# Two PSUM banks instead of three for the tails' ring, two instead of one for the tiles' down products, while tails and tiles run together

## The chip, the cores and the metric

The kernel runs on one core of one Trainium2 chip. The metric is device microseconds (us) from the start to the end of one execution. The engines run their own instruction streams in order and wait for each other through semaphores: PE (TensorE, matrix products into PSUM), ACT (ScalarE), DVE (VectorE), POOL (GpSimd) and SP (which issues most of the transfers). PSUM has eight banks here, numbered 0 to 7; each holds 512 fp32 values per partition.

## The reference, cut to what matters

Four layers run one after the other on x of 4 x 2048 tokens with 256 channels. Each is added to its input, after a layer norm:

```python
x = x + attention(layernorm(x))   # delta rule, 16 heads
x = x + ffn(layernorm(x))         # 32 experts, 8 per token, plus one shared expert
x = x + state(layernorm(x))       # scan over time, 16 states
x = x + quant(layernorm(x))       # rows and weights rounded to FP6, 256x256 product
```

```python
# the routed experts
g = einsum('th,eih->eti', x, expert_gate)
u = einsum('th,eih->eti', x, expert_up)
outs = einsum('eti,ehi->eth', silu(g) * u, expert_down)   # the "down product"
final = (outs of the 8 chosen experts * topk_w).sum(1)
# the state layer
delta = softplus(x @ W_delta.T + b_delta).mean(-1)
h = exp(delta * A) * h + delta * (x @ B.T)                # scan over the tokens
y = h @ C.T + D * x
# the quantizing layer
out = dequant(quant(x)) @ dequant(quant(weight)).T + bias
```

## The kernel before, in words

The 8192 tokens are worked in 16 blocks of 512 (128 tokens of each batch row). The program has three stages. In the first the blocks go through attention and the routing; each token's row is scattered to the lists of its 8 experts in memory. In the second the experts' lists are read back in **tiles** of at most 256 rows (some are halves of 128), 320 in all, in two halves: the tiles of the first 11 blocks, then those of the last 5. In the third each block has its **tail**: its 8 expert rows per token are gathered and added up (`combine`, DVE), then come the state layer and the quantizing layer. The tails of the first blocks need only the first half's tiles, so tails 0 to 8 run beside the tiles of the second half. The last six tails run alone, and so, but for the first steps of its `combine`, does tail 9, for which no tile is left.

**A tile** is worked in slots. Slot t holds, on PE in this order, `up_tile(t)` (gate and up products into one bank "GU", L712), `down_tile(t-3)` (the down product into a bank "YT", L720) and `turn_tile(t+2)` (the transposed rows of a later tile into bank "T", L699). On ACT the same slot holds `tile_gate(t)` (silu, L1333), `tile_out(t-3)` (empties YT, scaled by the routing weight, L1340) and `tile_in(t+2)` (empties T, L1138, or L1324 for a half tile). DVE multiplies gate and up (`tile_step`, L2053) and finds the routing weights for two tiles at a time (L2036 to L2045, in every second slot).

**A tail i** takes banks on PE in this order, with one slot of tiles between most steps: `quant_turns(i-1)` takes QT0 and QT1 (L444, transposes of the quantized rows xq of the block before); slot; `skips(i)` and `outputs(i)` take Y0 and Y1 (L829, L838); slot; `quant_rows(i-1, 0)` takes QO0 (L809 for the bias, then L818); slot; `quant_rows(i-1, 1)` takes QO1; slot; `delta_turns(i+1)` takes XT30 and XT31 (L444, transposes of the normalized rows xa of the block after); slot; `deltas(i+1)` takes DP0 and DP1 (L778) and `inputs(i+1)` takes MB (L786); slot; `means(i+1)` finishes MB (L797); three slots. These are 11 banks a tail, and 9 slots.

Who empties them: ACT copies QT0, QT1 out (`quantT`, L1138) and XT30, XT31 (`xT`, L1138), and takes DP0, DP1 through Abs and Relu (L1391, L1393) into a softplus of Exp and Ln with table loads between (L1395 to L1401). DVE adds Y0, Y1 and later QO0, QO1 to the block's rows (`add`, L2142, four per tail), and empties MB in `scan` (L2130).

DVE's order in a tail is: `combine` of two quarters of block i+1; the adds of Y0 and Y1; the statistics for the norms of block i (`stats_quant`) and i+1 (`stats_tail`, L1466); the adds of QO0 and QO1 of block i-1; `tail_rows(i+1)` (`off_tail`, L1473); `quant_rows(i)` (the FP6 rounding, L1479 to L1531); `scan(i+1)`; two more quarters of `combine`. The slots' DVE work lies between. ACT makes `xa` for block i+1 (L1114) after `off_tail`, behind one slot's work.

**The banks.** A bank is taken by `into` on PE. A list of banks is used in turn, and PE waits in its program order until the bank's user before has been emptied. Every engine works its own instructions in order, so whatever stands behind that wait on PE waits too.

```python
bank, use = ring.take(name, i, tile_banks.get(name, banks))
if use:
    pe.wait_ge(s_xe[bank], use)
```

The names "T", "GU" and "YT" find their banks in `tile_banks`; all other names use `banks`. Before the change `banks` is (0, 1, 2) in the first two stages and while tails and tiles run together, and all eight banks once the tiles are done (after tail 9's steps on PE, `if i == FIRST - 2`). While the tiles run alone `tile_banks` is `ALONE_BANKS`, after that `TILE_BANKS`.

Of the kernel before, what the change touches and what calls it, by code (L numbers as in the profile page):

```python
# [27 lines left out]
LOG_EXP = "natural_log_exp_and_others"  # L28

TILE_BANKS = {"T": (3,), "GU": (4, 5, 6), "YT": (7,)}  # L30
ALONE_BANKS = {"T": (3, 0), "GU": (4, 5, 6, 1), "YT": (7, 2)}
LAG, LEAD = 3, 2
EARLY = 16
# [62 lines left out]
def network_kernel(nc, x, wproj, wo, wdelta, wb_state, wgate, wc_state, wshared, wexp, wquant, sel,  # L96
                   ident, heads, mean, drow, brow, gbrow, convw, onorm, alog, bdelta, lower, out):
    T = x.shape[1]
# [57 lines left out]
    with ExitStack() as ctx:  # L156
# [265 lines left out]
        def _(pe):  # L422
# [13 lines left out]

            banks, tile_banks = (0, 1, 2), TILE_BANKS

# [153 lines left out]
            def tables(h):  # L592
                bank = into("CN", h)
                done(pe.matmul(ps[:, bank, 0:E], ones_all[:], macc[:, NC, :], start=True, stop=True), bank)
                if h:
                    slots(2)
                pe.wait_ge(s_tabf, h + 1)
                bank = into("TB", h)
                done(pe.transpose(ps[0:8, bank, 0:P], tab_f[:].rearrange("p w q -> p (w q)"), identity[:]), bank)
                pe.wait_ge(s_diag, h + 1)  # L600
                bank = into("BC", h)
                done(pe.matmul(ps[:, bank, 0:NQ * P], ones_all[:], diag[:].rearrange("p q n -> p (q n)"),
                               start=True, stop=True), bank)
# [120 lines left out]
            def slots(n):  # L724
                for _ in range(n):
                    t = next(tiles, None)
                    if t is None:
                        return
                    if t < NT:
                        up_tile(t)  # L730
                    if t >= LAG:
                        down_tile(t - LAG)
                    if t + LEAD < NT:
                        turn_tile(t + LEAD)
# [28 lines left out]
            tables(1)  # L763
            tile_banks = ALONE_BANKS
            slots(NTH[0] - EARLY)
            tile_banks = TILE_BANKS

            def delta_turns(i):
                pe.wait_ge(s_xn["tail"], i + 1)
# [92 lines left out]
            for i in range(NB):  # L862
# [20 lines left out]
                if i == FIRST - 2:  # L883
                    slots(NT)
                    banks = tuple(range(8))
# [1382 lines left out]
```

## Time and profile before

| what | us |
|---|---|
| median of 3 timed runs | 3207.68 (3204.53 to 3213.57) |
| the profiled execution, whole | 3208.47 |
| its span, first to last instruction | 3206.3 |
| stage of attention and routing | 0 to about 1636 |
| tiles alone | about 1636 to 2440 |
| tails beside tiles | about 2440 to 2960 |
| tails alone | about 2960 to 3206 |

Start times in the rows below are us from the span's start. A busy share is an average over a stage: which engine sets the pace is read from who waits for whom.

### The profile page before, as it was taken

To read this page: it belongs to the slowest core of one execution; us is meant where nothing else is said; L and a number is where in the kernel's file an instruction comes from. 1 tells how busy PE (TensorE), PEld (TensorE's weight loads), DVE (VectorE), ACT (ScalarE), POOL (GpSimd) and SP (SyncE) were. 2 spreads that over 40 slices of the span, in tenths; PEclk is the share of its full clock that TensorE was granted. 3 is DMA by queue.
4 is the path that set the end of the run, shared out by engine and by line. 5 is a ranking of instruction groups with operands and counts; after the bars stand their busy time and mean duration, and the time that the engine had idled before them with its cause. 6 is when DMAs were issued, how large, how long until landed. Compare 5 with 4: busy or idle time off the path is not lost. (4 is left out here: it accounts for less than half of the span.)

```text
span 3206.3 us, 109358 instructions
## 1 busy us (share of the span) xinstructions
PE 2577.6 (80%) x45968; PEld 1921.9 (60%) x45968; DVE 2125.4 (66%) x5160; ACT 1595.0 (50%) x2896; POOL 1114.5 (35%) x1092
## 2 busy tenths in 40 slices
PE   4578888788888877887688888888888889897666
PEld 2355555555555555555567777777776667665443
DVE  4788988888988888987334222222324668777996
ACT  5455555555545554643134444444445666655442
POOL 0000333333333333333325666666654323333000
PEclk8778888888888787887679999999999999998877
DMA  2000122221222221231137887887769667673521
GB/s 63 15 4 10 62 70 71 70 70 57 70 75 73 70 68 46 73 123 68 66 120 234 257 257 247 256 251 242 237 224 372 229 230 265 213 275 115 218 102 27
DMA packets 191580, 448.61 MB, mean 140 GB/s; under 512 B 34035, under 2 KB 83701, under 8 KB 182773
## 3 DMA queue, kind: packets, MB, share of 16 engines
q1 hardware_dynamic: 129652, 284.26, 28.1%
q0 software_dynamic: 52224, 148.97, 12.2%
q10 hardware_dynamic: 9216, 8.39, 0.9%
q8 instruction: 366, 6.00, 0.8%
q14 instruction: 122, 0.99, 0.1%
HBM read 266.07 MB, written 175.42 MB: 138 GB/s over the span
## 5 line engine op out<-in xcount | busy, mean ns | idle before, releaser
L1041 POOL DMA_INDIRECT scr_xs<-xn_r,idx x512 | 533.9, 1043 | 1186.0 <-PE ps L473 455.2
L1068 POOL DMA_INDIRECT scr_ys<-y,idx_t x576 | 580.4, 1008 | 661.4 <-ACT sg L1333 342.7
L712 PE MATMUL ps<-xT,wr 128*128 128x256 f32 (+1 forms) x2560 | 586.0, 374 | 89.2 <-issue 84.2
L2053 DVE TENSOR_TENSOR h<-sg,ps 128x256 f32<-128x256 f32 x320 | 125.0, 393 | 659.4 <-ACT sg L1333 541.3
L712 PEld LDWEIGHTS ps<-xT,wr 128*128 128x128 f32 x2560 | 449.5, 197 | 157.8 <-issue 110.9
L720 PE MATMUL ps<-wr,h 128*128 128x256 f32 x1152 | 315.1, 393 | 56.7 <-ACT y L1340 56.0
L1340 ACT ACTIVATE y<-ps,of_row 128x256 f32<-128x256 f32 x576 | 245.5, 475 | 129.0 <-PE ps L720 74.5
L1333 ACT ACTIVATE sg<-ps 128x256 f32<-128x256 f32 x320 | 117.2, 366 | 329.1 <-remote 156.6
L720 PEld LDWEIGHTS ps<-wr,h 128*128 128x128 f32 x1152 | 221.1, 198 | 91.7 <-issue 62.7
L527 PE MATMUL ps<-sq,w_proj 128*128 128x512 f32 x512 | 259.9, 646 | 5.3 <-issue 2.6
L1680 DVE TENSOR_TENSOR tu<-tu,tmp 128x60 f32<-128x60 f32 (+14 forms) x480 | 242.6, 505 | 16.5
L1677 DVE TENSOR_TENSOR tmp<-tu 128x60 f32<-128x60 f32 (+14 forms) x480 | 241.4, 503 | 13.4
L1138 ACT ACTIVATE xT<-ps 128x512 f32<-128x512 f32 x320 | 191.1, 604 | 97.5 <-remote 36.7
L457 PE MATMUL ps<-nq,kne 32*32 32x64 f32 x8192 | 180.0, 250 | 72.4 <-issue 29.9
L457 PEld LDWEIGHTS ps<-nq,kne 32*32 32x32 f32 x8192 | 161.6, 129 | 91.0 <-issue 61.5
L1601 DVE SCALAR_TENSOR_TENSOR conv<-raw,conv_w,conv 128x512 f32<-128x512 f32 x288 | 194.8, 745 | 17.0 <-ACT raw L1179 17.0
L699 PE MATMUL ps<-identity,xt 128*128 128x128 f32 x1152 | 183.8, 279 | 19.0 <-DMA xt<-scr_xs 14.4
L487 PEld LDWEIGHTS ps<-r_sb,tt 32*32 32x32 f32 x8192 | 131.4, 144 | 100.5 <-issue 57.9
L699 PEld LDWEIGHTS ps<-identity,xt 128*128 128x128 f32 x1152 | 149.3, 144 | 56.8 <-DMA xt<-scr_xs 18.1
L487 PE MATMUL ps<-r_sb,tt 32*32 32x16 f32 x8192 | 143.0, 205 | 49.6 <-DVE r_sb L1694 29.0
L567 PE MATMUL ps<-xT,w_shared 128*128 128x512 f32 x256 | 158.6, 753 | 21.5 <-DVE h_s L1827 19.7
L473 PEld LDWEIGHTS ps<-s_sb,nq 32*32 32x32 f32 x8192 | 104.9, 125 | 114.0 <-issue 113.1
(268 smaller groups left out, 4251.3 us busy)
## 6 DMA issues: line engine op xcount, KB each, us to landing
wr<-in_wexp SPq DMA_DIRECT2D x224, 384.0 KB
xt<-scr_xs SPq DMA_DIRECT2D x256, 280.0 KB
yg<-scr_ys SPq DMA_DIRECT2D x64, 1024.0 KB
scr_ys<-y,idx_t POOLq DMA_INDIRECT x576
scr_xs<-zeros SPq DMA_DIRECT2D x64, 140.0 KB
xt<-scr_xs SPq DMA_DIRECT2D x64, 140.0 KB
x_in<-in_x SPq DMA_DIRECT2D x64, 128.0 KB
x_res<-in_x SPq DMA_DIRECT2D x64, 128.0 KB, 2.6
```

The lines of the kernel that those rows point to most:

```text
L457: last = pe.matmul(ps[quad(q), AP + g, b * 128 + e * 64:b * 128 + e * 64 + 64], kne[quad(q), e, g, at], nq[quad(q), i % 2, :, g, at], star ...
L487: last = pe.matmul(ps[quad(q), RU, D + u * HD:D + (u + 1) * HD], tt[quad(q), c // 2, :, (c % 2) * H + u], r_sb[quad(q), u * HD:(u + 1) * H ...
L527: last = pe.matmul(ps[:, bank, :], w_proj[:, k, w, g * P:(g + 1) * P], xT[:, k, :], start=k == 0, stop=k == G - 1)
L699: last = pe.transpose(ps[:, bank, k * TILE + r * P:k * TILE + (r + 1) * P], xt[:, t % NX, r, k * P:(k + 1) * P], identity[:])
L712: last = pe.matmul(ps[:, bank, half * TILE:half * TILE + wide], wr[:, w % NW, at:at + EI], xT2[:, t % NH, k, 0:wide], start=k == 0, stop=k ...
L720: last = pe.matmul(ps[:, bank, r * D:(r + 1) * D], h2[:, t % NH, r * P:(r + 1) * P], wr[:, weights_of[t] % NW, 2 * G * EI:], start=True, s ...
L1041: nc.gpsimd.indirect_dma_start(xs[int(i >= FIRST)][:, :], bass.IndirectOffsetOnAxis(idx[:, i % NR, c, k:k + 1], 0), xn_r[:, i % NR, c, :], ...
L1068: nc.gpsimd.indirect_dma_start(ys[int(t >= NTH[0])][:, :], bass.IndirectOffsetOnAxis(idx_t[:, t % NRT, r:r + 1], 0), y2[:, t % NY, r, :], ...
L1340: last = nc.scalar.activation(y2[:, t % NY, r, :], ps[:, bank, r * D:(r + 1) * D], ACT.Copy, scale=of_row[:, t % NRT, r, 1:2])
L1601: last = V.scalar_tensor_tensor(dst, raw[:, n, :, k:k + TB], conv_w[:, n // G, n % G, k:k + 1], dst, ALU.mult, ALU.add)
L1677: sT.did(V.tensor_tensor(part, tu[:, :, j + 1:, j:j + 1].broadcast_to([P, 2, rows, j]), tu[:, :, j:j + 1, 0:j].broadcast_to([P, 2, rows, j ...
L1680: sT.did(V.tensor_tensor(tu[:, :, j + 1:, 0:j], tu[:, :, j + 1:, 0:j], part, ALU.add))
```

## The change

While tails and tiles run together, the tails' ring has the banks 0 and 1, and the down products take banks 7 and 2 in turn. Nothing else differs; no instruction is added, removed or moved. The stages before and after keep their banks.

```diff
 TILE_BANKS = {"T": (3,), "GU": (4, 5, 6), "YT": (7,)}
+BESIDE_BANKS = {"T": (3,), "GU": (4, 5, 6), "YT": (7, 2)}
 ALONE_BANKS = {"T": (3, 0), "GU": (4, 5, 6, 1), "YT": (7, 2)}
...
             tile_banks = ALONE_BANKS
             slots(NTH[0] - EARLY)
-            tile_banks = TILE_BANKS
+            banks, tile_banks = (0, 1), BESIDE_BANKS
```

## Rows read from the trace of the kernel before

**Rows 1.** By stage: length; busy PE, PEld, DVE, ACT, POOL; clock; DMA share; GB/s.
```profile
1636.00:2440.00 804.00, 691.57 (x3554) 590.58 (x3553) 218.16 (x852) 359.10 (x883) 464.20 (x482) 0.96 0.78 245
2440.00:2960.00 520.00, 450.07 (x2712) 350.06 (x2710) 364.10 (x826) 327.10 (x635) 185.51 (x166) 0.93 0.66 235
2960.00:3206.30 246.30, 160.89 (x928) 100.29 (x928) 212.72 (x377) 99.65 (x163) 1.81 (x2) 0.78 0.33 117
```

**Rows 2.** Groups by line, 2440 to 2960: busy, mean ns | idle before, releasers.
```profile
L720 PE MATMUL ps<-wr,h 128*128 128x256 f32 x332 | 96.6, 410 | 55.2 <-ACT y L1340 55.2
...
L699 PE MATMUL ps<-identity,xt 128*128 128x128 f32 x316 | 53.3, 287 | 2.0 <-DMA xt<-scr_xs 2.0
```

**Rows 3.** Timeline of PE, 2600 to 2650: start, length, instruction, [idle before <-releaser].
```profile
2611.94 1.12 PE L809 MATMUL ps<-bias_row,ones_all 1*128 1x512 f32 x2
...
2625.15 1.09 PE L444 MATMUL ps<-identity,xa 128*128 128x128 f32 x8 [1.97 <-ACT xa L1114]
...
2632.21 0.67 PE L786 MATMUL ps<-xT,w_bs 128*32 128x128 f32 x16
2632.80 1.99 PE L712 MATMUL ps<-xT,wr 128*128 128x256 f32 x8
2639.47 2.05 PE L720 MATMUL ps<-wr,h 128*128 128x256 f32 x4 [4.67 <-ACT y L1340]
2641.31 0.63 PE L699 MATMUL ps<-identity,xt 128*128 128x128 f32 x2
```

**Rows 4.** Timeline of ACT, the same stretch.
```profile
2623.02 2.07 ACT L1114 ACTIVATE xa<-x,off_tail,std_tail 128x256 f32<-128x256 f32 x4 [1.58 <-issue]
...
2631.24 0.68 ACT L1393 ACTIVATE sq<-ps,b_delta 128x512 f32<-128x512 f32 x1
...
2638.86 0.47 ACT L1340 ACTIVATE y<-ps,of_row 128x256 f32<-128x256 f32 x1
2639.21 0.60 ACT L1138 ACTIVATE xT<-ps 128x512 f32<-128x512 f32 x1
```

**Rows 5.** Timeline of DVE, the same stretch.
```profile
2612.91 1.28 DVE L2142 TENSOR_TENSOR x<-x,ps 128x512 f32<-128x512 f32 x2
...
2621.02 0.69 DVE L2142 TENSOR_TENSOR x<-x,ps 128x512 f32<-128x512 f32 x1 [2.64 <-PE ps L818]
...
2639.06 0.42 DVE L2053 TENSOR_TENSOR h<-sg,ps 128x256 f32<-128x256 f32 x1 [8.21 <-ACT sg L1333]
```

**Rows 6.** Timeline of PE in tails 1, 8 and 9.
```profile
2561.66 1.12 PE L809 MATMUL ps<-bias_row,ones_all 1*128 1x512 f32 x2
...
2573.51 1.09 PE L444 MATMUL ps<-identity,xa 128*128 128x128 f32 x8 [0.61 <-ACT xa L1114]
...
2918.66 1.12 PE L809 MATMUL ps<-bias_row,ones_all 1*128 1x512 f32 x2
...
2931.48 1.64 PE L444 MATMUL ps<-identity,xa 128*128 128x128 f32 x8 [2.24 <-ACT xa L1114]
...
2932.92 3.06 PE L712 MATMUL ps<-xT,wr 128*128 128x256 f32 x8
...
2966.83 1.12 PE L809 MATMUL ps<-bias_row,ones_all 1*128 1x512 f32 x2
...
2970.86 1.99 PE L818 MATMUL ps<-w_quant,quantT 128*128 128x256 f32 x8
```

**Rows 7.** Timeline of DVE in tails 1, 3, 8 and 9.
```profile
2563.09 1.28 DVE L2142 TENSOR_TENSOR x<-x,ps 128x512 f32<-128x512 f32 x2
...
2570.72 0.16 DVE L1473 SCALAR_TENSOR_TENSOR off_tail<-mv_tail,std_tail 128x4 f32<-128x4 f32 x1
...
2665.38 1.27 DVE L2142 TENSOR_TENSOR x<-x,ps 128x512 f32<-128x512 f32 x2
...
2919.41 1.28 DVE L2142 TENSOR_TENSOR x<-x,ps 128x512 f32<-128x512 f32 x2
...
2968.40 1.28 DVE L2142 TENSOR_TENSOR x<-x,ps 128x512 f32<-128x512 f32 x2
```

## The prediction, made before the changed kernel was run

> **What bounds the kernel now.** I read the busy times by stage first, to find the stretch that the diff touches: tails beside tiles, 520 us, with PE busy for 450, DVE for 364, ACT for 327 [rows 1]. No engine is full, so the pace comes from waits. Next the groups of that stretch. PE's largest wait is at the down products, 55.2 us, all of it for ACT's copy out of the one YT bank, while the turns behind them wait 2.0 us, for transfers only [rows 2]. That is the wait the second YT bank is aimed at. Then the timelines of PE, ACT and DVE side by side for one tail, to see what each engine does before and after that wait. The same shape comes back in tails 1 to 8:
>
> 1. PE makes DP0 and DP1, and ACT turns to the softplus with its table loads. No tile passes ACT meanwhile, so PE stops at the next down product, 4.67 us here [rows 3], and DVE stops at its next tile, 8.21 us here [rows 5].
> 2. When ACT comes back, DVE starts at 2639.06 [rows 5] and works without another wait until it has added Y0 and Y1 of tail 3, begun at 2665.38 [rows 7]. That is 26.3 us of DVE's own work (rounding, scan, four quarters of combine). In the other tails it is 25.3 to 26.3 us.
> 3. PE gets through its part of that time sooner, makes QO0 ahead of DVE's Y adds, then QO1. DVE's add of QO1 waits for PE (2.64 us [rows 5]), then come off_tail, ACT's xa, and the turn of xa on PE, which waits 1.97 us [rows 3]. Then DP again.
>
> So the loop runs through ACT (softplus), then DVE or PE side by side, then PE (QO1), DVE, ACT (xa), PE.
>
> **The change, part by part.** No instruction is added or taken away. Only waits move, and I cost each.
>
> *Second YT bank.* It frees the down product. But the next instruction on PE is the turn, into the only T bank, which ACT empties directly after YT in the same slot. At the stall shown YT is empty at 2638.86 + 0.47 = 2639.33 and T at 2639.21 + 0.60 = 2639.81 [rows 4]; PE started 0.14 after the first. Now PE can do the down product early, stops at the turn instead, and starts that at about 2639.95 where it started at 2641.31 [rows 3]. The lead is 1.36 us for a whole tile, about half for a half tile: some 10 us over nine such stalls. Part goes again, since PE's clock is low after the stall either way: the four down matmuls took 2.05 us there [rows 3], where four take 4 x 96.6 / 332 = 1.2 on the average [rows 2]. So the 55.2 us do not vanish; they move behind the down product. And the lead comes in step 2, where PE is ahead of DVE already. Whether it is worth anything depends on the other half of the change.
>
> The Trainium skill has a rule for both halves (page "Perfetto Trace Analysis", section "Optimizing Tensor Performance", Matmuls): independent matmul groups should rotate through different PSUM banks, so that emptying one overlaps the next group's matmuls. By it the YT pair would win up to the 55.2 us of [rows 2], and the tails' ring, one bank shorter, would lose somewhere. Above, the trace agrees with the mechanism but not with that gain, because a single T bank follows.
>
> *Two banks in the tails' ring.* Each take now waits for the take two back, not three. Going through the eleven:
> - QT0 behind DP1, QT1 behind MB: DP1 is emptied before `means`. MB is emptied by the scan, which DVE starts right after the rounding that QT0 waits for anyway. Nothing.
> - Y0, Y1 behind QT0, QT1: ACT copies those at the tail's start, and a slot lies between. If ACT is late it costs at most a copy's 0.6 us [rows 4], and ahead of the next wait, which covers it. Nothing.
> - XT30, XT31 behind QO0, QO1: the turn waits for xa, which comes after DVE's QO adds. Nothing.
> - DP0, DP1 behind XT30, XT31: `deltas` waits for both today. MB behind DP0: the Relu ends at 2631.24 + 0.68 = 2631.92 [rows 4], `inputs` starts at 2632.21 [rows 3]. The cover is DP1's product; without it PE would wait part of a 0.68 us Relu. Nothing.
> - **QO0 behind Y0, QO1 behind Y1.** Until now QO0 followed QT1, long empty. Now it waits for DVE's add of Y0, the end of step 2. QO1 comes a slot later and finds Y1 empty.
>
> The delay of QO0 is the start of the Y adds + 0.68 (one add) + 0.10 (release; 0.06 to 0.14 in the rows) - QO0's start today. Tail 1: 2563.09 + 0.78 - 2561.66 = 2.21 [rows 6, 7]. Tail 2: 2612.91 + 0.78 - 2611.94 = 1.75 [rows 3, 5]. Tails 3 to 7, read alike: 2.25, 1.70, 1.95, 1.91, 2.87. Tail 8: 2919.41 + 0.78 - 2918.66 = 1.53 [rows 6, 7]. Sum 16.2 us.
>
> How much reaches the loop? In the even tails all of it: xa waits for DVE, DVE for QO1. In the odd tails ACT starts xa later than off_tail allows: in tail 1 off_tail ends at 2570.88 [rows 7], xa starts 2.08 + 0.06 before 2573.51 [rows 6], at 2571.37; it could start at 2571.0. Such slack takes 0.41, 0.45, 0.16 and 0.20 off, 1.2 together. Left: **15.0 us**. Behind the delayed QO0 stand a tile's slot, QO1 and the turn of xa; ACT's softplus waits for those, DVE for that, and POOL's stores of tiles too.
>
> With the delay, QO0 starts when DVE is ready, so a lead of PE in step 2 only lengthens PE's wait at QO0. The second YT bank is worth nothing in tails 1 to 8; in tail 0, which has no QO, a few tenths. I take -0.2.
>
> *Tail 9* has no tile slots. QO0 starts today at 2966.83 and QO1 ends at 2970.86 + 1.99 = 2972.85 [rows 6], 6.02 later. Behind Y0, emptied at 2968.40 + 0.78 = 2969.18 [rows 7], QO1 ends at 2975.20, and DVE's last add starts 1.4 us later than its 2973.8. From there DVE sets the end (212.72 of 246.30 us busy [rows 1]): **+1.4**.
>
> *PE's clock.* PE will stand 1.5 to 3 us at QO0, where it never stood. Waits of that length have halved its clock at times: after 1.97 us at 2625.15 the eight transposes took 1.09 us, as usual; after 2.24 us at 2931.48 they took 1.64 and the eight L712 matmuls behind them 3.06 instead of 1.99 [rows 3, 6]. That is 0.55 + 1.07 = 1.6 us, and QO0 to QO1 is on the loop. Two of the four waits of this kind in the even tails were followed by such a fall. Bounds: 0 and 8 x 1.6 = 12.8. Five of the eight new waits are below 2 us, three above; I take three falls, **+5**.
>
> Sum: 15.0 + 1.4 - 0.2 + 5 = 21 us on the profiled execution's 3208.47, 3229.7. The median of the runs is 0.8 lower; on it **3229**.
>
> **Rivals.**
> - *The YT pair wins.* The 55.2 us are the largest wait of the stretch. If DVE's Y adds came before PE wants QO0, there would be no new wait, and PE's lead would count: 10 us gained, 3198; all of the stall, which only a free T bank would give, 3153. It decides once DVE is 1.5 to 2.9 us sooner in step 2. Against it: DVE shows no idle time there that a faster PE could fill. 0.10.
> - *The wait is swallowed.* PE waits for xa in all eight tails (0.61 to 2.24 us shown [rows 3, 6]). If xa did not move, only what exceeds that wait would count: 1.6 each in tails 1, 3 and 5, 1.9 in 7, 6.7 together, 8.1 with tail 9, and the time would be 3216 without falls of the clock. For it: in the odd tails xa hangs on ACT's norm chain. Against it: QO1's add stands before off_tail in DVE's order, and DVE already waits for it. 0.13.
> - *The clock falls at every new wait.* 16.2 + 12.8 = 29 us, 3237; more if PE's lead from the YT bank makes the waits longer. The Trainium skill's page "TensorE: Matmul & The Clock Gate" (section "What's actually happening") says that the array's clock is throttled by default and activity releases it, which speaks for falls. The rows show both outcomes after waits of this length. 0.22.
> - *The change does nothing* cannot be: both lists are read at every take.
>
> **How the numbers follow.** The forecast, a delayed QO0 with up to half of the waits followed by a fall, has 0.55: 3220 to 3234, and 3229 within it. With the rival of the clock slower has 0.77. About 0.3%, or 10 us, is what a measurement of this kernel tells from no change; the swallowed wait lies within it (0.13), the YT win mostly outside (0.10). Leaving out the win and the last of the clock's case, the range is 3211 to 3242.
>
> **What would show it.** The group of L720 loses nearly all its wait for ACT y, and L699 shows a new one for ACT's xT, of 35 to 50 us. L809 or its weight load shows eight waits for DVE x L2142 of 1.5 to 3.5 us. The tails from 1 to 8 each take some 2 us longer; the tails alone keep their length within 2 us. It is wrong if L809 shows no such wait, if DVE's stretch from its first tile after the softplus to the Y adds becomes shorter than 25 us, or if xa keeps its place while QO1 moves.

## The result and the profile after

The changed kernel takes 3247.18 us (median of 10 runs, 3241.33 to 3251.19). Ten runs of the kernel before, in the same comparison, have a median of 3214.01 us. The ratio is 1.0097 [1.0077, 1.0116]: the change makes the kernel slower by 31 us (25 to 37). The forecast was +21 us. Its direction came true, and so did the wait that it named; what PE's clock costs behind that wait was put too low. The size was a third too small, and 3247 lies above the range (3211 to 3242). Of the 18 us between 3229 and 3247, 6 are the kernel before itself, whose first three runs had a median of 3207.68; the rest is the change.

The profiled execution after took 3256.13 us with a span of 3254.0, more than any of those ten runs, so its parts are read for where the time went and the timed ratios for how much. In the code after, lines are numbered one higher than before (L720 is L721, L809 is L810 and so on).

First the stages of the changed kernel, answering to [rows 1]: length; busy PE, PEld, DVE, ACT, POOL; clock; DMA share; GB/s.

```profile
1636.00:2440.00 804.00, 693.74 (x3540) 593.34 (x3538) 218.57 (x850) 358.69 (x879) 463.92 (x480) 0.95 0.76 242
2440.00:2960.00 520.00, 438.24 (x2572) 341.52 (x2572) 340.81 (x778) 307.41 (x597) 173.36 (x158) 0.90 0.67 238
2960.00:3254.00 294.00, 196.58 (x1087) 124.84 (x1086) 237.71 (x428) 121.81 (x205) 12.54 (x12) 0.78 0.29 103
```

In the 520 us after 2440 PE now does 2572 matmuls where it did 2712, and its clock there is 0.90 instead of 0.93 [rows 1]. The tails beside tiles, which used to end near 2960, reach into the third row.

The groups of 2440 to 2990, answering to [rows 2]: busy, mean ns | idle before, releasers.

```profile
L721 PE MATMUL ps<-wr,h 128*128 128x256 f32 x329 | 88.1, 384 | 0.0
...
L700 PE MATMUL ps<-identity,xt 128*128 128x128 f32 x322 | 53.6, 284 | 52.9 <-ACT xT L1139 30.6 <-ACT xT L1325 14.3 <-DMA xt<-scr_xs 7.9
...
L810 PE MATMUL ps<-bias_row,ones_all 1*128 1x512 f32 x32 | 19.7, 699 | 19.5 <-DVE x L2143 16.4 <-issue 3.0
```

The 55.2 us at the down products [rows 2] are gone, all of them, and 44.9 us (30.6 + 14.3) have appeared one instruction later, at the turns, for ACT's copy out of the one T bank. The other 7.9 us there are waits for transfers at the start of the stretch. And QO0, which never waited, waits 19.5 us: 16.4 for DVE's add of Y0, and 3.0 ("issue", one wait, in tail 3) with no releaser that the profile shows.

Then PE's timeline: the stall behind the softplus, tails 1 and 2, and tail 9. It answers to [rows 3] and [rows 6].

```profile
2539.52 1.03 PE L721 MATMUL ps<-wr,h 128*128 128x256 f32 x4
2545.68 0.66 PE L700 MATMUL ps<-identity,xt 128*128 128x128 f32 x2 [5.13 <-ACT xT L1139]
...
2571.62 1.12 PE L810 MATMUL ps<-bias_row,ones_all 1*128 1x512 f32 x2 [2.99 <-DVE x L2143]
2572.67 3.13 PE L819 MATMUL ps<-w_quant,quantT 128*128 128x256 f32 x8
2575.60 1.63 PE L713 MATMUL ps<-xT,wr 128*128 128x128 f32 x8
...
2584.72 1.09 PE L445 MATMUL ps<-identity,xa 128*128 128x128 f32 x8 [0.19 <-ACT xa L1115]
...
2624.85 2.07 PE L810 MATMUL ps<-bias_row,ones_all 1*128 1x512 f32 x2 [2.51 <-DVE x L2143]
2626.86 3.78 PE L819 MATMUL ps<-w_quant,quantT 128*128 128x256 f32 x8
...
2641.24 1.63 PE L445 MATMUL ps<-identity,xa 128*128 128x128 f32 x8 [1.97 <-ACT xa L1115]
...
3009.71 2.07 PE L810 MATMUL ps<-bias_row,ones_all 1*128 1x512 f32 x2 [6.39 <-DVE x L2143]
3011.71 3.78 PE L819 MATMUL ps<-w_quant,quantT 128*128 128x256 f32 x8
...
3017.42 3.51 PE L819 MATMUL ps<-w_quant,quantT 128*128 128x256 f32 x8
```

The eight L818 matmuls of QO0 took 1.99 us before, and now take 3.13 and 3.78: behind the wait PE runs with its clock at half for a while. From the start of QO0 to the turn of xa tail 1 takes 13.10 us where it took 11.85, tail 2 takes 16.39 where it took 13.21 [rows 3, 6]. In tail 9 the stretch from QO0's start to QO1's end takes 3017.42 + 3.51 - 3009.71 = 11.2 us instead of 6.0.

The same from the granted clock (the column after POOL's), first after, around QO0 of tails 1, 2 and 9:

```profile
2571.60:2575.60 4.00, 3.98 (x11) 2.66 (x12) 3.83 (x16) 1.43 (x3) 0.00 (x0) 0.72 1.05 431
2626.80:2632.80 6.00, 6.00 (x18) 4.89 (x18) 2.84 (x14) 3.57 (x6) 0.00 (x0) 0.62 1.03 412
3009.70:3021.00 11.30, 11.22 (x20) 6.04 (x20) 4.72 (x19) 2.29 (x5) 0.00 (x0) 0.52 0.98 399
```

and before, at the same steps:

```profile
2561.60:2565.60 4.00, 4.00 (x21) 2.97 (x20) 3.79 (x12) 2.05 (x3) 1.87 (x2) 1.00 1.03 406
2611.90:2617.90 6.00, 6.00 (x27) 4.51 (x26) 5.78 (x22) 4.09 (x7) 0.96 (x1) 1.00 1.04 412
2966.80:2972.90 6.10, 6.05 (x24) 3.46 (x20) 5.85 (x18) 1.22 (x3) 0.00 (x0) 1.00 1.01 377
```

Full speed before (2.4 GHz); after, the lower level (1.2 GHz) for about half of the first stretch, more of the second and nearly all of the third.

The clock also falls at a place where PE waited before. Behind the turn of xa that ends tail 2, before and after:

```profile
2625.10:2630.10 5.00, 4.95 (x26) 3.93 (x27) 4.64 (x7) 2.33 (x6) 1.92 (x2) 1.00 1.04 394
```

```profile
2641.20:2646.20 5.00, 4.96 (x20) 4.34 (x21) 4.65 (x7) 2.33 (x6) 1.93 (x2) 0.66 0.96 374
```

PE's wait for xa is 1.97 us in both, and the clock behind it 1.00 before and 0.66 after. DP0 starts 5.21 us behind the turn instead of 3.53. At the end of tail 4 it is the same (0.66 instead of 1.00, 5.64 us instead of 3.96), and in the ring of two alone, below, too.

DVE's timeline of tails 1 and 9, answering to [rows 5] and [rows 7]:

```profile
2544.79 0.42 DVE L2054 TENSOR_TENSOR h<-sg,ps 128x256 f32<-128x256 f32 x1 [9.49 <-ACT sg L1334]
...
2570.89 1.28 DVE L2143 TENSOR_TENSOR x<-x,ps 128x512 f32<-128x512 f32 x2
...
2581.54 0.69 DVE L2143 TENSOR_TENSOR x<-x,ps 128x512 f32<-128x512 f32 x1 [5.01 <-PE ps L819]
...
3008.97 1.28 DVE L2143 TENSOR_TENSOR x<-x,ps 128x512 f32<-128x512 f32 x2
...
3020.97 0.69 DVE L2143 TENSOR_TENSOR x<-x,ps 128x512 f32<-128x512 f32 x1 [4.75 <-PE ps L819]
```

From DVE's first tile after the softplus to its adds of Y0 and Y1 it takes 26.1 us, as before (25.3 to 26.3 in the eight tails): DVE's own work has not become shorter. What has grown is its wait for QO1, 5.01 us here where it was 1.35.

### The profile page after: what moved, and what is told of

It reads as the page before. It is cut to its first block and busy times, and to the rows that moved or that the text cites. A ratio compares the mean times of both kernels' runs of the same rounds, so it can differ in the third digit from the quotient of the medians.

```text
span 3254.0 us, 109358 instructions
## 1 busy us (share of the span) xinstructions
PE 2605.0 (80%) x45968; PEld 1937.0 (60%) x45968; DVE 2125.9 (65%) x5160; ACT 1596.6 (49%) x2896; POOL 1114.3 (34%) x1092
## 5 line engine op out<-in xcount | busy, mean ns | idle before, releaser
L713 PE MATMUL ps<-xT,wr 128*128 128x256 f32 (+1 forms) x2560 | 594.5, 378 | 89.1 <-issue 84.1
L713 PEld LDWEIGHTS ps<-xT,wr 128*128 128x128 f32 x2560 | 457.0, 201 | 159.3 <-issue 110.5
L721 PE MATMUL ps<-wr,h 128*128 128x256 f32 x1152 | 309.1, 387 | 1.9 <-DVE h L2054 1.9
L721 PEld LDWEIGHTS ps<-wr,h 128*128 128x128 f32 x1152 | 221.9, 197 | 32.5 <-DVE h L2054 2.3
```

What stands on the lines that cost most here:

```text
L713: last = pe.matmul(ps[:, bank, half * TILE:half * TILE + wide], wr[:, w % NW, at:at + EI], xT2[:, t % NH, k, 0:wide], start=k == 0, stop=k ...
L721: last = pe.matmul(ps[:, bank, r * D:(r + 1) * D], h2[:, t % NH, r * P:(r + 1) * P], wr[:, weights_of[t] % NW, 2 * G * EI:], start=True, s ...
```

## The experiments

Two things change at once, so the first question is which of them costs. Theory A: QO0 in a ring of two waits for DVE's adds of Y0, and PE's clock falls behind that wait. Theory B: PE's lead from the second YT bank makes it worse. Theory C: another of the eleven takes is tied. "Tails 1 to 8" below is the time from the turn of xa for tail 1 to that for tail 9 on PE in the profile, "rest" from there to the span's end. Each ratio is against the kernel before, run on the same chip. Its median there was between 3199 and 3214 us, so rows are compared by their ratios.

| kernel | us | ratio | tails 1 to 8 | rest |
|---|---|---|---|---|
| before | 3214.01 | 1 | 410.9 | 274.8 |
| the change | 3247.18 | 1.0097 [1.0077, 1.0116] | 442.6 | 281.9 |
| ring of two alone | 3245.34 | 1.0097 [1.0077, 1.0118] | 435.9 | 278.9 |
| ring of two, QO in a bank of their own | 3246.21 | 1.0091 [1.0062, 1.012] | 430.1 | 281.1 |
| the change, Y added early in blocks 0 to 8 | 3222.69 | 1.003 [1.0014, 1.0045] | 411.6 | 281.1 |
| before, Y added early in blocks 0 to 8 | 3215.22 | 1.0014 [0.9996, 1.0032] | 413.5 | 275.4 |
| ring of two, PE kept busy at QO0 | 3232.26 | 1.0092 [1.0065, 1.0119] | 432.4 | 277.7 |
| the change, Y early in blocks 0 to 9 | 3210.62 | 1.0011 [0.9995, 1.0026] | 410.2 | 279.2 |
| ring of two, Y early in blocks 0 to 9 | 3209.82 | 1.0016 [1.0002, 1.003] | 412.9 | 276.0 |
| before, ACT's slot ahead of the softplus | 3161.96 | 0.9861 [0.9843, 0.9879] | 370.2 | 271.6 |
| the change, Y early, ACT's slot ahead | 3160.44 | 0.9875 [0.9853, 0.9898] | 373.7 | 271.1 |
| the change, ACT's slot ahead | 3189.63 | 0.996 [0.9943, 0.9978] | 397.4 | 275.6 |
| before, Y early, ACT's slot ahead | 3151.13 | 0.9857 [0.9832, 0.9882] | 370.0 | 270.9 |

### The ring of two alone

```diff
-BESIDE_BANKS = {"T": (3,), "GU": (4, 5, 6), "YT": (7, 2)}
+BESIDE_BANKS = {"T": (3,), "GU": (4, 5, 6), "YT": (7,)}
```

> Ring of two banks, YT left at its one bank. Theory A (all of the loss comes from QO0 waiting for DVE's add of Y0, and from the falls of PE's clock that follow that wait; the YT pair is worth nothing): as slow as the change, +25 to +40 us over the kernel before, with eight waits of L809 for DVE, 16 us in sum or less than a third more, and L720's 50 us wait for ACT back. Theory B (the YT pair lets PE run ahead, so that it stands longer at QO0, and only that brings the falls): +15 to +22 us, most QO0 stretches at the usual length.

Measured: 1.0097, the same as the whole change. Bank 2 stands idle here, and the kernel is as slow as with it. The groups of 2440 to 2980:

```profile
L721 PE MATMUL ps<-wr,h 128*128 128x256 f32 x324 | 94.5, 411 | 48.5 <-ACT y L1341 48.5
...
L810 PE MATMUL ps<-bias_row,ones_all 1*128 1x512 f32 x32 | 17.9, 640 | 14.7 <-DVE x L2143 7.8 <-issue 6.9
```

The down products wait again, 48.5 us up to 2980 and 8.0 more right behind it (55.2 in all before), and QO0 waits 14.7 us, 4.8 less than with the YT pair: without the pair PE arrives later at the same bank. So the lead of the pair shows as a longer wait at QO0, and in the times not at all. Whether that longer wait also brings more falls of the clock is not told apart: the two profiles differ (31.7 and 25.0 us in tails 1 to 8), the two timed ratios do not.

### QO0 and QO1 in a bank of their own

```diff
+BESIDE_BANKS = {"T": (3,), "GU": (4, 5, 6), "YT": (7,), "QO0": (2,), "QO1": (2,)}
...
-                    banks = tuple(range(8))
+                    banks, tile_banks = tuple(range(8)), {}
```

> The tails' ring has two banks for everything but QO0 and QO1, which have bank 2 for themselves; YT has one bank. QO0 now follows QO1 of the tail before, long empty; QO1 follows QO0. Theory A: within 5 us of the kernel before, no wait of L809 for Y0; at most a few tenths per tail where QO1 waits for DVE's add of QO0. Theory C (the shorter ring costs at the other takes too, Y behind QT, MB behind DP0): still +8 to +20 us.

The second edit gives QO0 and QO1 all banks again once the tiles are done, like the other names.

Measured: 1.0091. It was expected to take the loss away, and it did not. PE's timeline of tail 1 tells why:

```profile
2579.39 1.12 PE L810 MATMUL ps<-bias_row,ones_all 1*128 1x512 f32 x2
...
2586.80 1.62 PE L810 MATMUL ps<-bias_row,ones_all 1*128 1x512 f32 x2 [2.17 <-DVE x L2143]
2588.35 3.78 PE L819 MATMUL ps<-w_quant,quantT 128*128 128x256 f32 x8
```

QO0 goes without a wait. But QO1 now follows QO0 in one bank, and DVE adds QO0 only after the adds of Y and the statistics, so QO1 waits instead (0.65 to 2.38 us in tails 1 to 8, 5.30 in tail 9). In five of the eight tails and in tail 9 the L819 matmuls behind that wait take 3.5 to 3.8 us instead of 1.99. This does not speak against the mechanism: the wait for DVE's position was moved one step down the loop. It does show that a tie of QO to another late add of DVE's costs as much as the tie to Y0's.

### Y added earlier

DVE's adds of Y0 and Y1 are moved ahead of the last quarter of `combine`, so that Y0's bank is free when PE wants QO0. The same edit on the kernel before is the control.

```diff
                     combine_between(i + 1, 2, share)
+                    if i < FIRST - 2:
+                        add("Y", i)
                     combine_between(i + 1, 3, share)
...
             def quant_means(i):
-                add("Y", i)
+                if i >= FIRST - 2:
+                    add("Y", i)
```

> The change, with DVE's two adds of Y moved ahead of the last quarter of combine in tails 0 to 8 (same instructions, other order), so that Y0 is empty some 3.3 us sooner. Theory A: the waits of QO0 nearly vanish and the falls of the clock with them: within 6 us of the kernel before. If the lead of the YT pair is real and now reaches the loop, up to 10 us faster than before. If the falls have another cause than the wait at QO0, half of the loss stays: +12 to +20 us.

> The kernel before with the same move of DVE's adds of Y: the control for the run above. Nothing waits for Y0 early there, so theory A expects it within 5 us of the kernel before; in tails where DVE then has to wait for PE's Y product it may lose up to 1 us each. The difference of the run above to this one is what the two edits cost once QO0's wait is gone: 0 to -10 us by A, +10 or more by C.

Measured: 1.003 on the change, 1.0014 on the kernel before. The waits of PE from 2560 to 2960 in the changed kernel with the earlier adds (us in all, times, longest):

```profile
PE ps L700 <- ACT xT L1139: 18.5, 4, 5.0
PE ps L445 <- ACT xa L1115: 12.8, 8, 2.2
...
```

QO0 does not appear any more, and tails 1 to 8 take 411.6 us, as before the change. Two thirds of the loss (0.97 - 0.30 = 0.67%, some 21 us) are bought back by one moved step of DVE, with both bank lists as the change has them. The edit by itself wins nothing. What is left sits behind tail 8: block 9's adds stand where they stood, and its QO0 still waits 5.14 us.

### PE kept busy while it would wait

On the ring of two alone, PE does one or four matmuls into the idle bank 2 ahead of QO0; nobody reads what they write.

```diff
+                    if m == 0 and i < FIRST - 2:
+                        for _ in range(1 if i % 2 else 4):
+                            pe.matmul(ps[:, 2, 0:D], identity[:], w_delta[:, 0, :], start=True, stop=True)
                     bank = into(f"QO{m}", i)
```

> The run with the ring of two alone, plus added matmuls of 256 columns into the idle bank 2 right ahead of QO0's wait: four in tails 1, 3, 5, 7 and 9, one in the others (about 0.43 us each). The wait is no shorter, only filled; nothing reads what is added. If idle PE lowers its own clock (theory A), the odd tails' stretch from QO0 to the turn of xa goes back from 13.1 to about 11.5 us and tail 9's shrinks too: 6 to 10 us faster than the ring of two alone, although work is added. If those 1.7 us per odd tail have another cause, no faster, or slower by what is added.

Measured: 1.0092, which cannot be told from 1.0097. PE's timeline of tail 1 (lines are three higher again):

```profile
2562.93 1.89 PE L811 MATMUL ps<-w_delta,identity 128*128 128x256 f32 x8
2565.07 1.12 PE L813 MATMUL ps<-bias_row,ones_all 1*128 1x512 f32 x2 [0.25 <-DVE x L2146]
2566.12 1.99 PE L822 MATMUL ps<-w_quant,quantT 128*128 128x256 f32 x8
...
2576.51 1.09 PE L445 MATMUL ps<-identity,xa 128*128 128x128 f32 x8 [0.20 <-ACT xa L1118]
```

Filled with work, the place of the wait is followed by QO0 at full speed (1.99 us), and QO0 to xa is back at 11.4, 11.4 and 11.2 us in three of the four odd tails, where the ring of two alone has 13.1, 13.1 and 12.9. So in these three tails the fall does come from standing. In tail 7 it came all the same (13.9), and tail 4, which has one added matmul, got a fall that the ring alone has not (14.5 instead of 12.8). The 6 to 10 us that were expected did not show: three times 1.7 us are 0.16% of the kernel, too little for these intervals, and the delay itself stays. The experiment shows that standing brings falls, not what they cost in the timed runs.

### Y added earlier in block 9 too

The bound of the moved adds goes from `FIRST - 2` to `FIRST - 1`, on the change and on the ring of two alone.

> The change with DVE's adds of Y ahead of the last quarter of combine in tails 0 to 9; the run above had this for tails 0 to 8 only and kept 6.3 us in tail 9, where QO0 still waited 5.1 us and PE's clock was low after it. Theory A: that goes too, less 1.3 us that DVE waits for tail 9's Y product: within 5 us of the kernel before. If tail 9's loss has another cause: +8 us as before.

> As the run before this one, but with one YT bank: the ring of two alone with the early adds. The difference between the two is what the second YT bank is worth where QO0 does not wait. Theory A (the lead is lost at the turn's T bank and behind DVE): 0 to 3 us. The rule of rotating banks: the YT pair is 10 us or more better.

Measured: 1.0011 and 1.0016. With the adds moved in all blocks up to 9 the whole loss but 0.1 to 0.2% is gone, with either list of YT banks. So theory C keeps no more than that, and the second YT bank is worth nothing that can be measured even where no wait at QO0 can swallow its lead. The ring of two, from 2560 to 2960:

```profile
PE ps L721 <- ACT y L1341: 43.2, 10, 5.9
PE ps L445 <- ACT xa L1115: 10.2, 8, 2.2
...
```

It keeps 43.2 us of waiting at the down products, the changed kernel has 0 there, and their times cannot be told apart. The step to block 9 is worth 0.19% by the two ratios of the changed kernel, but their intervals overlap; its profile still shows a wait of 3.41 us at that QO0.

### The stall itself: a slot of ACT ahead of the softplus

If the stall at the down product is neither YT's nor T's, it belongs to ACT, which is away in the softplus. In tail 2 before the change ACT first stood idle 3.23 us for DP, and then left the tiles alone for the softplus. ACT's slots between a tail's steps are dealt out in shares; three shares instead of two before the softplus, two instead of three behind it, let it do a tile in that idle time. No bank changes.

```diff
                     delta_turns(i + 1)
-                    share(2)
-                    softplus(i + 1)
                     share(3)
+                    softplus(i + 1)
+                    share(2)
                     decays(i + 1)
```

> The kernel before with one edit on ACT: the tile slot that stood after the softplus stands ahead of it, where ACT waits some 3 us for DP today. It tells what PE's 5 us stall at the down products (55 us in all) hangs on. Theory A (on ACT's order: the softplus keeps the next slot from ACT, and one slot more ahead of it costs nothing): the stall at the down products goes or moves to the means behind the softplus and shrinks by 2 to 3 us a tail, 15 to 30 us faster than before. If the stall hangs on the banks, no change.

Measured: 3161.96 us against 3207.55, 0.9861 [0.9843, 0.9879], 46 us (39 to 50 by the interval) less. ACT's timeline of tail 2:

```profile
2616.68 0.39 ACT L1333 ACTIVATE sg<-ps 128x256 f32<-128x256 f32 x1 [0.57 <-PE ps L712]
2617.17 0.47 ACT L1340 ACTIVATE y<-ps,of_row 128x256 f32<-128x256 f32 x1
2617.54 0.60 ACT L1138 ACTIVATE xT<-ps 128x512 f32<-128x512 f32 x1
2619.32 0.69 ACT L1391 ACTIVATE sq<-ps,b_delta 128x512 f32<-128x512 f32 x1 [1.18 <-PE ps L778]
```

A whole tile slot (silu, YT, T) now stands between the turn of xa and Abs. The waits of PE from 2560 to 2900:

```profile
PE ps L797 <- ACT sq L1401: 11.2, 7, 1.8
PE ps L444 <- ACT xa L1114: 9.5, 8, 2.2
PE ps L720 <- ACT y L1340: 2.0, 5, 0.5
```

The stall is 2.0 us. In its place PE waits 11.2 us for the softplus's result at `means`. DVE's wait for silu, the other half of the stall, falls too; before (2560 to 2940):

```profile
DVE h L2053 <- ACT sg L1333: 65.8, 15, 10.4
```

and with the slot ahead (2560 to 2900):

```profile
DVE h L2053 <- ACT sg L1333: 26.6, 17, 4.2
```

DVE waits 39 us less, and tails 1 to 8 are 40.7 us shorter. That DVE's wait fell by as much as the tails shortened is why I put the gain down to DVE's path and not to PE's; the two were not varied separately.

Three more kernels combine the edits.

> The change with both other edits: DVE's early adds of Y (tails 0 to 9) and ACT's tile slot ahead of the softplus. Theory A (QO0's wait gone by the early adds, the stall at the down products gone by the slot): as fast as the kernel before with the slot ahead alone, 0.9861 of the kernel before, within 0.3%. If the second YT bank was worth something after all: up to 0.98.

> The change with ACT's tile slot ahead of the softplus, DVE's order as it was. Theory A: QO0 still waits for DVE's add of Y0 in every tail. With the stall before it gone DVE starts sooner, but so does PE; the loss against the slot ahead alone stays at 15 to 35 us, 0.990 to 0.997 of the kernel before. If the ring of two costs only while PE stalls at the down products: 0.986.

> The kernel before with both edits, its banks as they were: the control for the first run of this call. Theory A: 0.984 to 0.989 of the kernel before; the early adds free nothing here that is waited for. The first run of this call against this one is the change of banks with its wait removed: within 0.3%.

Measured: the change with ACT's slot ahead alone 0.996, with the earlier adds as well 0.9875; without any bank change, slot ahead and earlier adds, 0.9857. Against 0.9861 for the slot alone the change still costs 1.0%, and its price is again the wait at QO0:

```profile
PE ps L798 <- ACT sq L1402: 11.2, 7, 1.7
PE ps L445 <- ACT xa L1115: 7.3, 7, 2.0
PE ps L810 <- DVE x L2143: 7.1, 4, 2.3
PE ps L810 <- issue: 2.9, 2, 1.5
...
```

With that wait removed as well, the change (0.9875) cannot be told from the two kernels that have the banks of before (0.9861 and 0.9857): all three beat the kernel before and the changed one, and the second YT bank is worth nothing measurable here either.

## Why the prediction was wrong in size

- **What bounds the kernel.** Right. The loop runs through ACT's softplus and then DVE's step; the 55.2 us at the down product were no bound of PE's own. The slot ahead of the softplus confirms it from the other side: taking ACT's absence away is worth 46 us, taking away PE's wait for the bank nothing.
- **Second YT bank, -0.2 us.** Right. The wait went to the turn (44.9 us, forecast 35 to 50), the lead into QO0's wait. 1.0097 with and without the pair, 1.0011 and 1.0016 once QO0 is free. The rival of a YT win (3198 or 3153) falls. The Trainium skill's rule (page "Perfetto Trace Analysis", section "Optimizing Tensor Performance", Matmuls) is that independent groups should rotate through banks, so that emptying one overlaps the next group's matmuls. The trace agrees with the overlap (the wait at the down products goes from 55.2 us to 0). In the runs it gained nothing, as the wait moved on to the one T bank, and the ring made shorter to pay for it lost 31 us.
- **Two banks in the tails' ring: only QO0 matters.** Right: moving the Y adds removes the loss. The rival that it is swallowed by the wait for xa falls too; xa moved.
- **The delay, 16.2 us, 15.0 net.** Right. From the turn of xa to the next QO0 the eight tails together grew by 18.1 us in the changed kernel and 19.6 in the ring alone. 3.4 us of either are the two falls of the clock behind xa, at the ends of tails 2 and 4 (1.7 us each in DP0's start). That leaves 14.8 and 16.2 us.
- **PE's clock, +5 us from three falls.** This is the step that failed. From QO0 to the next turn of xa I allowed 5 - 1.2 = 3.8 us for the eight tails; in the profile they grew by 13.6. Taking tail by tail the length that it has without a fall (in the even tails as before, in the odd ones 11.4, 11.4, 11.2 and 12.2, as with the slot of ACT ahead), seven of the eight lost 1.66, 3.2, 1.65, 3.3, 1.66, 1.7 and 1.66 us, together 14.8. So not three falls of 1.6 but seven, two of them double, and with the two behind xa 18.2 us against the 5 of the sum. Each tail is some 4 us longer (31.7 / 8) instead of 2. I had taken the share of falls from four waits for xa, two of which were followed by one, and put waits under 2 us on the safe side. In tail 6 a wait of 0.94 us was followed by one too. The ring of two alone shows four such falls, 6.7 us, at shorter waits, and the same two behind xa.
- **Tail 9, +1.4 us.** The same term again, left out altogether: I moved QO0 and kept 6.02 us from its start to QO1's end. It took 11.2 at a clock of 0.52, 5.2 us more, and with nothing beside it DVE's last add starts 12.0 us after the Y adds instead of 5.4. From the turn of xa for tail 9 on the profile grew by 7.1 us; in the timed runs 0.30% were left when only tails 1 to 8 were mended, of which the moved adds may cost 0.14% by themselves (1.0014, which cannot be told from 1).
- **The sum.** In the profile tails 1 to 8 grew by 31.7 us (forecast 19.8) and the rest by 7.1 (1.4), 38.8 together. A further 8.9 us of that execution lie ahead of the turn of xa for tail 1, 2.5 of them already at the first tile (1638.71 instead of 1636.23), long before the change begins; across all the profiles this start lies between 2504 and 2540. I take this, and not the change, to make the profiled execution longer than the timed ones: the changed kernel with the adds moved up to block 9 starts as late (2530.56) and costs nothing measurable. So 31 us, not 48, is the price. The 38.8 are above it too, and the ring alone, at the same ratio, shows 25.0 + 4.1 = 29.1: a profile is one execution, and these two differ in how many falls they have. With the delays as forecast, 31 us leave some 15 (9 to 21) for the clock, tail 9 included, where I had 5.
- **The rival of a fall at every wait** came nearest: its +29 us lies within 25 to 37, where +21 does not, though it too left tail 9 at full speed. Of its condition "more if PE's lead makes the waits longer" the profile shows the longer waits (19.5 us at QO0 against 14.7 in the ring alone); that they cost more is not shown, as the two ratios are the same. The Trainium skill's page "TensorE: Matmul & The Clock Gate", section "What's actually happening", says that the default is the throttled state and activity releases it; 0.72, 0.62 and 0.52 behind the new waits against 1.00 at the same steps before agree with that.

## What to carry to other kernels

Before a bank is moved from one ring to another, find for each take of the shortened ring which engine empties the bank two back and where that step stands in that engine's order: a tie to a late step costs its whole delay, and moving that step (here one add) may remove it. A wait that a second buffer makes vanish is worth only what the next buffer and the other engines allow; here the owner of the stall was ACT's order, and two lines there were worth 46 us. When PE gets a new wait, price the slower clock behind it for every occurrence, the unhidden last one above all.

## What the runs showed of the hardware

Waits of PE of only 0.94 to 3.47 us, with PE busy before and after, were followed by the lower clock in seven of eight cases, at 1.7 or 3.2 to 3.3 us each; the eighth wait was 1.74 us long. In the ring of two alone four of eight were, of 2.20 to 3.00 us, and four of 0.44 to 2.08 us were not. Behind a wait for xa of 1.97 us, at the same step, the clock was 1.00 before the change and 0.66 after. So the length of the wait alone does not tell whether the clock falls. The fall need not begin with the wait's end: in tail 1 L810 still took its usual 1.12 us right behind the wait and L819 then 3.13 instead of 1.99. Where that stretch of tail 1 was filled with matmuls, L822 took 1.99.
